# The bias's parts made four slots earlier, and scan steps moved behind the dec product and behind the turned queries

## The chip, the cores and the metric

One Trainium2 chip, all 8 NeuronCores, each running the same program on its own 16 of the 128 batches; nothing is exchanged between them. The metric is the device time in microseconds of the slowest core.

## The reference

For each batch of 256 rows by 512 features (`x`) and a context of the same shape:

- `q = layernorm(x)`; keys and values are both the context. Eight heads of width 64. Input and forget gates of each position come from `concat(q, k, v)` times small matrices (`igate`, `fgate`).
- `cs = cumsum(log_sigmoid(fgate))`; `log_D[s,t] = cs[s] - cs[t] + igate[t]` for t up to s; `D = exp(log_D - rowmax)`; `C = (q k^T / 8) * D`; `h = C v / (max(|sum C|, exp(-rowmax)) + eps)`; then a layer norm per head and a factor `out_w`. `x1 = x + h`.
- `y = fp8(layernorm(x1)) @ fp8(kernel)` scaled back, rounded to bf16, plus a bias; `out = x1 + y`.

The kernel folds the bias into the matmul: three bf16 parts of `bias / s_out` are kept in 96 rows (`b_parts`) and are multiplied by a block of 1/32 (`b_ones`) as the first matmul of each y tile.

## The kernel before

**Slots.** Every engine has an instruction list of its own, written out by hand: a prelude, and then `slot(m)` for m from -12 to 19. In its slot m an engine works on batches m-4 to m+10, so a batch passes through many slots. The same m is not the same time on each engine: the dec product (`matrix`, L1213) of batch b is in DVE's slots b and b+1, the scores that feed it (`scores`, L669) in PE's slots b-3, the exponentials (`decay`, L858) in ACT's slots b-2 and b-1. Waits are semaphores between these in-order lists, so what an engine has not reached, and all that is queued behind a waiting instruction, stands still.

**One batch.** ACT normalises the queries (`norm_apply`, L898), PE turns them (`turn_round`, L587), ACT keeps them (`keep_turned`, L845), PE sums the gates (`gates`, L602). PE writes the exponents (`arg`, L649 to L652, four quarters), ACT exponentiates each (`decay`), PE makes the scores in two halves, DVE multiplies each half by the exponentials (`matrix`). PE then makes the output of the first 128 rows (`within(b, 0)`, L703), carries the state across (`across`, L716), and makes the second (`within(b, 1)`). DVE's `carried` (L1220), `keep_heads` (L1229), `head_stats` (L1252), `normaliser` and `normaliser_clip` (L1234, L1241) and `head_centre` (L1263) follow; PE's `states` (L682) waits for `normaliser_clip` of the batch before. POOL does `head_norm` (L396), `scale_heads` (L403), `residual` (L408), `head_var` (L1534), `weigh_keys` (L1523). `quantise` (L1005) on ACT feeds `ffn` on PE (bias L749, L751), and DVE's `finish` (L1313) ends the tile.

**Groups of four.** The gate scan is made for four batches at once, for batches 0 (prelude), 4, 8 and 12. Its steps: PE `scan_rows` (L622); ACT `scan_abs`, `scan_exp`, `scan_relu`, `scan_log` (L910, L927, L922, L931); DVE `scan_sums` (L1321), `scan_a` (L1332), `scan_max` (L1339); ACT `parts_high` (L937); POOL `scan_rest` (L415); ACT `parts_middle` (L941); POOL `parts_low` (L419); then SyncE stores the parts and loads them as operands of `arg`. Groups 4, 8 and 12 have `scan_abs` in ACT's slots 0, 4 and 8, and `scan_a` and `scan_max` in DVE's slots 2, 6 and 10. `parts_high` is the last step of those ACT slots; the next slot begins with `quantise`.

**The weights.** DVE and POOL split and round the ffn weights in four pieces (`split_weights`, L363 to L365, `round_weights`, L369 to L374) during the prelude and the first slots. `bias_rows` (L1175 to L1181, seven DVE steps, each waiting for the one before) is at the end of DVE's slot 1. SyncE's list issues the load of `b_ffn` late in the prelude, and it shares the semaphore `weights_in` with the load of `w_out`.

**Keeping the clock.** `keep_clock` (L610) issues matmuls whose result nobody reads, where a slot has no other work for PE.

## Time and profile before

| | us |
|---|---|
| runs | 280.99, 281.18, 286.83 (median 281.18) |
| profiled execution, all around | 278.45 |
| its span, slowest core (core 0) | 276.6 |
| spans of the 8 cores | 270.9 to 276.6 |
| PE busy / PE weight load | 217.2 (79%) / 145.3 (53%) |
| DVE busy | 214.1 (77%) |
| ACT busy | 169.6 (61%) |
| POOL busy | 189.6 (69%) |
| DMA moved | 52.48 MB, 190 GB/s in the mean |

Busy shares are averages over the prelude (to about 52 us), the filling (to about 100 us), the steady slots and the drain. Times in rows are from the start of the span. A row's bracket gives the engine's idle time before the instruction and the instruction of another engine that ended it; "issue" means that the profile shows no releaser.

### The profile page before, as it was taken

How to read it: one execution, taken by the hardware profiler on the slowest of the kernel's cores; microseconds unless marked ns; L12 is line 12 of the kernel's file. 1: busy time of each engine (PE TensorE's matmuls, PEld its weight loads, DVE VectorE, ACT ScalarE, POOL GpSimd, SP SyncE). 2: the span in 40 equal slices, each digit the busy share in tenths (PEclk: the TensorE clock that was granted, in tenths of full speed). 3: DMA queues.
4: the chain of work that ended last, by engine and by line, in shares of the span. 5: the costliest groups of instructions: out<-in, count | busy, mean ns of one | idle time of the engine just before them, and what ended most of it. 6: DMA issues, size and time to landing. Idle time of an engine off the chain costs nothing.

```text
span 276.6 us, 10155 instructions; the slowest of 8 cores (270.9 to 276.6 us)
## 1 busy us (share of the span) xinstructions
PE 217.2 (79%) x3970; PEld 145.3 (53%) x3970; DVE 214.1 (77%) x542; ACT 169.6 (61%) x400; POOL 189.6 (69%) x170
## 2 busy tenths in 40 slices
PE   0089168699676989977989999897899999987483
PEld 0065034456464766665666676665656666644141
DVE  3436574585849799985898988799898999999952
ACT  2395663845824779676779786855666647645160
POOL 1995099889316866862698767679879798779700
PEclk9999757799959799997999999999999999999868
DMA  6979998993823384987284768736366536223024
GB/s 186 300 229 333 291 302 204 237 288 129 273 96 119 98 263 122 272 258 256 96 242 149 263 181 297 205 112 198 121 210 204 177 117 216 92 89 130 0 79 159
DMA packets 19179, 52.48 MB, mean 190 GB/s; under 512 B 3832, under 2 KB 6008, under 8 KB 19128
## 3 DMA queue, kind: packets, MB, share of 16 engines
q1 hardware_dynamic: 18608, 51.50, 59.2%
q8 instruction: 34, 0.56, 0.9%
q10 hardware_dynamic: 520, 0.28, 0.4%
q14 instruction: 17, 0.14, 0.2%
HBM read 41.72 MB, written 10.06 MB: 187 GB/s over the span
## 4 chain that ended last, share of the span: by engine, by line
PE 50%; DVE 14%; DMA 11%; issue 11%; ACT 9%; SPq 1%; ACTq 1%; POOL 1%; DVEq 0%; POOLq 0%
PE work L703 10%; PE y L751 7%; DMA x_sb<-in_x 6%; PE qk L669 6%; PE turn L587 3%; PE work L682 3%; DMA query_parts<-parts 3%; PE turn L602 3%; DMA arg_queries<-query_parts 3%; PE y L749 2%; ACT zq L1005 2%; DVE x L1263 2%; PE arg L649 2%; PE work L716 2%; PE turn L610 2%
## 5 line engine op out<-in xcount | busy, mean ns | idle before, releaser
L396 POOL TENSOR_TENSOR x<-x,h_r 128x512 f32<-128x512 f32 x30 | 32.0, 1066 | 26.9 <-DVE x L1263 17.5
L403 POOL TENSOR_TENSOR x<-x,w_out 128x512 f32<-128x512 f32 x30 | 41.7, 1389 | 2.5 <-POOL x L396 0.5
L703 PE MATMUL work<-c_first,dec 128*64 128x65 f32 x512 | 37.1, 227 | 6.1 <-issue 4.1
L703 PEld LDWEIGHTS work<-c_first,dec 128*64 128x64 f32 x512 | 33.2, 141 | 15.4 <-issue 15.4
L669 PE MATMUL qk<-qT,kT 64*64 64x128 f32 (+1 forms) x1024 | 31.4, 262 | 8.0 <-DVE dec L1213 5.7
L703 PE MATMUL work<-c_sb,dec 128*64 128x65 f32 x512 | 37.4, 227 | 0.0
L408 POOL TENSOR_TENSOR x<-x,o_sb 128x512 f32<-128x512 f32 x29 | 36.7, 1284 | 0.0
L858 ACT ACTIVATE dec<-arg 128x384 f32<-128x384 f32 x64 | 30.5, 477 | 7.4 <-PE arg L652 7.3
L669 PEld LDWEIGHTS qk<-qT,kT 64*64 64x64 f32 x1024 | 26.7, 141 | 15.0 <-issue 12.5
L703 PEld LDWEIGHTS work<-c_sb,dec 128*64 128x64 f32 x512 | 33.1, 141 | 0.2 <-issue 0.2
L1213 DVE TENSOR_TENSOR dec<-qk,dec 128x768 f32<-128x768 f32 x32 | 30.3, 947 | 3.2 <-PE qk L669 3.0
L751 PE MATMUL y<-w_ffn,zq 128*128 128x512 bf16 x112 | 29.1, 382 | 0.0
L1189 DVE BATCH_NORM_STATS2 bn<-x_sb 128x6 f32<-128x512 f32 x32 | 21.0, 683 | 9.8 <-DMA x_sb<-in_x 8.4
L1252 DVE BATCH_NORM_STATS2 bn_h<-g_sb 128x6 f32<-128x128 f32 x128 | 28.2, 282 | 0.0
L1263 DVE TENSOR_TENSOR x<-g_sb,bn_h 128x512 f32<-128x512 f32 x30 | 27.0, 900 | 0.3 <-issue 0.3
L1313 DVE SCALAR_TENSOR_TENSOR o_sb<-y,s_out,x 128x512 f32<-128x512 f32 x28 | 20.8, 743 | 5.6 <-PE y L751 5.5
L997 ACT ACTIVATE z_bf<-x,nb,r 128x512 bf16<-128x512 f32 x30 | 22.8, 806 | 3.5 <-DVE nb L1288 3.3
L872 ACT ACTIVATE g_sb<-work 128x520 f32<-128x520 f32 x16 | 9.7, 608 | 23.1 <-PE work L703 23.1
L1523 POOL TENSOR_TENSOR k_w<-c_sb,facs 128x512 f32<-128x512 f32 x16 | 17.4, 1087 | 7.4 <-ACT facs L956 6.4
L1271 DVE BATCH_NORM_STATS2 bn<-x 128x6 f32<-128x512 f32 x30 | 20.4, 682 | 1.8 <-POOL x L408 1.8
L1005 ACT ACTIVATE zq<-y,s_inv 128x1024 fp8e4<-128x1024 bf16 x15 | 16.7, 1110 | 8.0 <-PE y L730 8.0
L587 PE MATMUL qk<-ident,q_nat 128*128 128x128 f32 x12 | 3.3, 431 | 22.3 <-ACT q_nat L898 22.3
(168 smaller groups left out, 563.5 us busy)
## 6 DMA issues: line engine op xcount, KB each, us to landing
c_sb<-in_ctx SPq DMA_DIRECT2D x16, 520.0 KB, 6.2
x_sb<-in_x SPq DMA_DIRECT2D x16, 512.0 KB, 7.7
kT<-in_keys SPq DMA_DIRECT2D x16, 512.0 KB, 9.1
o_sb<-in_x SPq DMA_DIRECT2D x16, 512.0 KB, 4.4
out<-o_sb SPq DMA_DIRECT2D x15, 512.0 KB, 3.4
c_first<-in_ctx SPq DMA_DIRECT2D x32, 130.0 KB, 4.7
arg_queries<-query_parts SPq DMA_DIRECT2D x15, 144.0 KB
query_parts<-arg_queries SPq DMA_DIRECT2D x2, 576.0 KB
```

The source lines that it names most:

```text
L396: eng.tensor_tensor(h, h, h_r[:, t * NH:(t + 1) * NH].unsqueeze(2).broadcast_to([P, NH, DH]), ALU.mult).then_inc(h_normed[t].sem, 1)
L403: eng.tensor_tensor(h, h, w_out[:, :], ALU.mult).then_inc(h_scaled[t].sem, 1)
L408: eng.tensor_tensor(x1_at(b, t), x1_at(b, t), o_sb[:, b.k % OWN_RING, t, :], ALU.add).then_inc(x1_set[t].sem, 1)
L669: last = mm(out[0:Q, u, to, :] if lower else out[Q:P, u, to, :], kT[half, r, c, key * Q:(key + 1) * Q], qT[half, r, c, query * Q:(query + ...
L703: last = mm(work_ps[rows, u, c * W:(c + 1) * W], heads_dec[:, slot * Q:(slot + 1) * Q], src, start=True, stop=True)
L751: last = mm(y_bank(b, t), (zq_wide if wide_z else quantised(b))[:, c, t * P:(t + 1) * P], w_ffn[:, c, :], start=False, stop=c == C - 1)
L858: af(dec[:, b.k % 2, q, :], arg_ps[:, 0:U * HEAD], ACT.Exp).then_inc(decays[q].sem, 1)
L997: done = af(z_at(b, t), x1_at(b, t), ACT.Identity, bias=nb2[:, t:t + 1], scale=r2[:, t:t + 1])
L1005: af(quantised(b).rearrange("p c s -> p (c s)"), z_bank(b), ACT.Copy, scale=s_inv[:, 0:1], saturate=False).then_inc(z_quantised.sem, 1)
L1213: tt(mine, qk_ps[:, :, 0:U * HEAD], mine, ALU.mult).then_inc(weighted[p].sem, 1)
L1252: done = ve.bn_stats(bn_h[:, first:first + U, :].rearrange("p u k -> p (u k)"), g_sb[:, b.k % 2, t, c, 1:1 + U * DH].rearrange("p (u d) -> ...
L1263: tt(x1_at(b, t).rearrange("p (c u d) -> p c u d", c=C, u=U), g_sb[:, b.k % 2, t, :, 1:1 + U * DH].rearrange("p c (u d) -> p c u d", u=U), ...
```

## The change

1. `bias_rows` is split: its two constant steps go to the end of the DVE prelude's constants (`bias_constants`), its other five into DVE's slot -2, ahead of `norm_scale(m + 8)`. The load of `b_ffn` is issued right behind `load_first(ZERO)` and has a semaphore of its own.
2. DVE's `scan_a` and `scan_max` go from ahead of `matrix(m, 0)` to behind it and behind `keep_heads(m - 1)`.
3. On ACT, `keep_turned(m + 8, 0)` goes ahead of `scan_relu` and `scan_log` in slots that have both (slots 0 and 4); `normaliser_square` is now behind it there.
4. In the prelude, the first batch's `norm_scale` and `norm_apply` come ahead of the second batch's statistics.

```diff
@@ scale_heads
-                queue.wait_ge(weights_in, 32)
+                queue.wait_ge(weights_in, 16)
@@ sync prelude
             load_first(ZERO)
+            sp.dma_start(b_ffn[:, :], bias.partition_broadcast(P)).then_inc(bias_in, 16)
             begin_x(Batch(7))
...
             load_c(Batch(2))
-            sp.dma_start(b_ffn[:, :], bias.partition_broadcast(P)).then_inc(weights_in, 16)
             begin_x(Batch(9))
@@ scalar slot
                     scan_exp(m + 4)
+                if ahead(m + 8) and scans(m + 4):
+                    keep_turned(m + 8, 0)
+                if scans(m + 4):
                     scan_relu(m + 4)
                     scan_log(m + 4)
                 if live(m):
                     normaliser_square(m)
-                if ahead(m + 8):
+                if ahead(m + 8) and not scans(m + 4):
                     keep_turned(m + 8, 0)
@@ scalar prelude
-                if index >= 1:
+                if index == 0:
+                    for t in range(T):
+                        norm_apply(Batch(0), t)
+                if index >= 2:
                     for t in range(T):
                         norm_apply(Batch(index - 1), t)
@@ vector
+            def bias_constants():
                 step(ve.memset(b_ones[:, :], 1.0 / 32))
                 step(ve.reciprocal(s_out_inv[:, :], s_out[:, :]))
+
+            def bias_rows():
+                bias_done[0] = 2
+                dve.wait_ge(bias_in, 16)
+                val, part = v_val[0:BIAS_ROWS, :], v_tmp[0:BIAS_ROWS, :]
                 step(ts(val, b_ffn[0:BIAS_ROWS, :], s_out_inv[0:BIAS_ROWS, :], None, ALU.mult))
...
@@ vector slot
-                if scans(m + 2):
-                    scan_a(m + 2)
-                    scan_max(m + 2)
                 if live(m):
                     matrix(m, 0)
...
                 if live(m - 1):
                     keep_heads(m - 1)
+                if scans(m + 2):
+                    scan_a(m + 2)
+                    scan_max(m + 2)
+                if live(m - 1):
                     head_stats(m - 1, 0)
                     normaliser(m - 1)
+                if m.k == -2:
+                    bias_rows()
                 if ahead(m + 8):
                     norm_scale(m + 8)
...
-                if m.k == 1:
-                    dve.wait_ge(weights_in, 32)
-                    bias_rows()
@@ vector prelude
                 if index == 0:
                     gate_weights()
-                if index >= 1:
+                    norm_scale(Batch(0))
+                if index >= 2:
                     norm_scale(Batch(index - 1))
             norm_scale(Batch(GROUP - 1))
             scan_constants()
             scale_constants()
+            bias_constants()
```

## Rows read from the trace of the kernel before

**Rows 1.** The page, chain that ended last: share of the span by engine.
```profile
PE 50%; DVE 14%; DMA 11%; issue 11%; ACT 9%; SPq 1%; ACTq 1%; POOL 1%; DVEq 0%; POOLq 0%
```

**Rows 2.** Timeline of PE, 76 to 80 us: start, duration, instruction, idle before.
```profile
77.95 0.34 PE L703 MATMUL work<-c_first,dec 128*64 128x65 f32 x1 [3.49 <-issue]
```

**Rows 3.** Timeline of DVE, 44 to 96 us: first and last of seven bias steps, dec.
```profile
73.18 0.17 DVE L1175 MEMSET b_ones<- 96x128 bf16 x1
...
76.17 0.68 DVE L1181 TENSOR_TENSOR b_parts<-v_tmp,b_parts 32x512 bf16<-32x512 f32 x1
76.89 0.96 DVE L1213 TENSOR_TENSOR dec<-qk,dec 128x768 f32<-128x768 f32 x1
```

**Rows 4.** Timeline of ACT, 44 to 96 us, its slot 0.
```profile
71.32 0.73 ACT L922 ACTIVATE z_relu<-scan,b_neg 32x128 f32<-32x128 f32 x2
72.07 0.41 ACT L931 ACTIVATE z_abs<-z_abs 32x256 f32<-32x256 f32 x1
...
72.71 0.60 ACT L845 ACTIVATE qT<-turn 128x512 f32<-128x512 f32 x1
```

**Rows 5.** The chain in order of time, 60 to 100 us: start, length, instructions.
```profile
62.85 1.15 PE work L703 x32
...
77.95 2.00 PE work L703 x32
```

**Rows 6.** Timeline of PE, 119 to 129 us: two pauses.
```profile
120.31 0.60 PE L669 MATMUL qk<-qT,kT 64*64 64x64 f32 x17 [1.47 <-issue]
...
126.84 1.17 PE L622 MATMUL scan<-g_part,gsel 128*32 128x128 f32 x20 [1.84 <-issue]
```

**Rows 7.** Timeline of DVE, 44 to 96 us, its slot 2.
```profile
85.59 1.08 DVE L1339 TENSOR_TENSOR_SCAN am<-am 32x256 f32<-32x256 f32 x1
```

**Rows 8.** Timeline of PE, 86 to 91 us.
```profile
87.81 0.90 PE L669 MATMUL qk<-qT,kT 64*64 64x128 f32 x32 [2.02 <-DVE dec L1213]
...
89.61 1.11 PE L682 MATMUL work<-c_sb,k_w 128*64 128x65 f32 x16 [0.33 <-DVE h_n L1241]
```

**Rows 9.** Timeline of PE, 140 to 144 us.
```profile
141.64 0.90 PE L669 MATMUL qk<-qT,kT 64*64 64x128 f32 x32 [1.27 <-DVE dec L1213]
...
142.96 0.38 PE L749 MATMUL y<-b_parts,b_ones 96*128 96x512 bf16 x1
```

**Rows 10.** Timeline of ACT, 134 to 158 us.
```profile
140.53 0.63 ACT L937 ACTIVATE parts<-am 32x512 bf16<-32x512 f32 x1 [0.53 <-DVE am L1339]
141.07 1.09 ACT L1005 ACTIVATE zq<-y,s_inv 128x1024 fp8e4<-128x1024 bf16 x1
```

**Rows 11.** Timeline of POOL, 183 to 206 us.
```profile
189.63 1.15 POOL L415 TENSOR_TENSOR rest<-am,parts 32x512 f32<-32x512 f32 x1
```

**Rows 12.** The chain in order of time, 183 to 206 us.
```profile
193.10 0.21 POOL h_v L1534
```

**Rows 13.** Timeline of DVE, 118 to 134 us.
```profile
130.46 0.68 DVE L1321 TENSOR_TENSOR_SCAN ncs<-z_abs,z_relu 32x256 f32<-32x256 f32 x1 [3.18 <-ACT z_abs L931]
131.77 0.75 DVE L1313 SCALAR_TENSOR_TENSOR o_sb<-y,s_out,x 128x512 f32<-128x512 f32 x1 [0.63 <-PE y L751]
```

**Rows 14.** Timeline of DVE, 44 to 96 us: the first norm_scale of the slots.
```profile
48.17 0.34 DVE L1206 TENSOR_SCALAR nb<-mv,r 128x1 f32<-128x1 f32 x2 [3.46 <-ACT r L887]
```

**Rows 15.** Timeline of all engines, from 0 us: POOL and DVE side by side.
```profile
37.45 1.10 POOL L371 TENSOR_TENSOR f_tmp<-x 128x512 f32<-128x512 f32 x1
...
37.69 1.15 DVE L364 TENSOR_SCALAR g_sb<-g_sb 128x512 int32<-128x512 int32 x1
...
38.87 0.71 DVE L365 TENSOR_SCALAR g_sb<-g_sb 128x512 f32<-128x512 f32 x1
```

**Rows 16.** Timeline of all engines, 42 to 62 us.
```profile
46.58 1.92 POOL L372 TENSOR_SCALAR f_tmp<-f_tmp 128x512 f32<-128x512 f32 x1
...
49.28 1.27 POOL L374 TENSOR_TENSOR w_ffn<-g_sb 128x512 bf16<-128x512 f32 x1
...
51.58 0.30 PE L649 MATMUL arg<-arg_queries,arg_keys 112*64 112x256 bf16 x1 [0.81 <-DMA arg_queries<-query_parts]
```

More of the change, by code:

```diff
@@ L238, in build_kernel @@
         weights_split, ffn_w_set = sem("weights_split"), sem("ffn_w_set")
-        bias_set = sem("bias_set")
+        bias_set, bias_in = sem("bias_set"), sem("bias_in")
         x_stats, x_moments, x_log, x_rstd = step("x_stats"), step("x_moments"), step("x_log"), step("x_rstd")
@@ L1163, in split_weights, with step @@
                 split_e4m3fn(ve, w_ffn[:, c, :], s_inv[:, 1:2], val, mag, step)
-            def bias_rows():
-                steps = [0]
-                def step(ins):
-                    steps[0] += 1
-                    ins.then_inc(bias_set, 1)
-                    dve.wait_ge(bias_set, steps[0])
-                val, part = v_val[0:BIAS_ROWS, :], v_tmp[0:BIAS_ROWS, :]
+            bias_done = [0]
+            def step(ins):
+                bias_done[0] += 1
+                ins.then_inc(bias_set, 1)
+                dve.wait_ge(bias_set, bias_done[0])
+            def bias_constants():
                 step(ve.memset(b_ones[:, :], 1.0 / 32))
                 step(ve.reciprocal(s_out_inv[:, :], s_out[:, :]))
+            def bias_rows():
+                bias_done[0] = 2
+                dve.wait_ge(bias_in, 16)
+                val, part = v_val[0:BIAS_ROWS, :], v_tmp[0:BIAS_ROWS, :]
                 step(ts(val, b_ffn[0:BIAS_ROWS, :], s_out_inv[0:BIAS_ROWS, :], None, ALU.mult))
```

## The prediction

> **What bounds the kernel now.** I read the page's shares first: no engine is above 79% of the span, and the chain that ended last is PE for half, then DVE, DMA and ACT [rows 1]. So the engines wait for each other in turn, and a part of the change is worth what it does to the wait that ends last at its place. I then read each engine's timeline around each edit. The largest single pause of PE between 60 us and the end is 3.49 us in its slot -1 [rows 2]: `within(1, 0)` needs the second dec product of batch 1, and DVE makes that product only behind the seven bias steps at the end of its slot 1. The steps run from 73.18 to 76.85, the product from 76.89, and PE restarts at 77.95 [rows 2, 3]. In slots 2, 6 and 10 PE also waits for the dec product while DVE makes `scan_a` and `scan_max` (2.02 and 1.27 us in slots 2 and 6 [rows 8, 9]). The other cores' timelines have the same pauses.
>
> **The change part by part.** The profiled execution took 278.45 us, its span 276.6, and the median of the runs is 281.18; I sum against the profiled one and carry the difference to the median, 2.73 us above it.
>
> *Bias off slot 1.* Seven steps go, 3.67 us, and their seams [rows 3]. But on ACT `keep_turned`, 0.60 us, is now ahead of relu and log [rows 4]. ACT was free for it at 71.29; the turn was done about 0.2 later; so the log ends at about 73.3 instead of 72.48, and `scan_sums`, which DVE's product follows, is 0.8 late. The product starts at about 74.0 instead of 76.89, and PE at 75.05 instead of 77.95: **-2.9**. Behind its old pause PE ran slowly: 32 matmuls of `within` took 2.00 us against 1.15 in an undisturbed place [rows 5], and the stretch to DVE's `carried` was 4.7 us, so full speed would give 4.7 x (1 - 1.15 / 2.00) = 2.0 us more. PE's new pause would be about 1.7 us (filler ends at 73.35). After a pause of 1.47 us 17 scores took 0.60 us, full speed; after one of 1.84, 20 gate sums took 1.17 us, where 32 of the same take 1.08 in slot 0 [rows 6]. 1.7 is between them: 0 to 2.0, and I take half, **-1.0**.
>
> *The bias in slot -2.* The five steps left last 3.3 us and start at about 44.7, behind `norm_moments`; `norm_scale(6)` ran at 48.17 after 3.46 us of idle time [rows 14]. On paper they fit. But POOL rounds weights all through this window [rows 16]. A DVE step on SBUF that came during a POOL tensor_tensor ran on to that one's end and 0.3 us more: L364, behind POOL's L371, took 1.15 instead of 0.43 us; L365 during POOL's long L372 took 0.71 [rows 15]. Worked through POOL's operations in this order, the chain ends at 49.4, 1.2 us late. PE has 0.8 us before it misses anything, since its first `arg` waited for the parts' load [rows 16]. Left is 0.4, of which DVE's wait for a later x load takes some: **+0.3**. Bounds 0 and +2.3 (below). The bias load itself, 128 KB, took 7.7 us to land; issued near 25.6 it is there by 44. SyncE is past it before its next wait, for the fourth batch's queries, at 36.2; the x loads that it is moved past start 1.4 us sooner. Both at nothing: DMA is over 90% busy there either way, and if that cover is gone the cost is its 0.4 us of transfer.
>
> *`scan_a` and `scan_max` behind the product.* They last 1.8 us (0.69 and 1.08 [rows 7]). The product is earlier by that and PE's scores with it. But `normaliser_clip` keeps its place in DVE's sum, and PE's `states` waits for it already [rows 8]: that end of the gain is gone. What is late next is the parts' chain, by the product and `keep_heads`, some 1.5 us. `parts_high` stands on ACT ahead of `quantise`, and `scan_rest` and `parts_low` on POOL ahead of `head_var` and `residual`. In slot 6 the product would start near 138.75, `scan_max` end at 141.98 instead of 140.50, `quantise` at 143.6 instead of 142.16, and PE's bias matmul, which ran at 142.96 [rows 9], starts at 143.65: **0.7 lost, not 1.27 won**. POOL, 1.35 late in `head_var` and `residual`, holds ACT's `head_log` and DVE's `mix_stats`, and the loss at `carried` is **+0.9**. In slot 10 the chain itself goes through `head_var` [rows 12], which follows `scan_rest` directly on POOL [rows 11]; `quantise` is behind `parts_high` as in slot 6 [rows 10]: **+1.4**. In slot 2 there is no ffn yet; POOL's scaling comes later in the new timing and delays `head_centre` less, so **+0.5**. If these waits have more slack than I see, the edit costs 0; if PE's dec waits simply go, it brings 2.0 + 1.3 + 1.4 = 4.7. I take the cost, because every one of the queued steps has a row beside it.
>
> *`keep_turned` ahead of relu and log.* In slot 0 it is counted. In slot 4 (around 130 us) PE was slow, the turn is done at 130.5, and the scan's log is 0.9 to 1.8 us later; DVE has 0.63 us before `finish` [rows 13]. 0.3 to 1.2: **+0.6**. What it wins, PE's next turn, waited 1.12 us in slot 0 only, and there the product is late anyway. In slot 8 nothing is ahead and nothing changes.
>
> *First batch's apply earlier.* PE's first turns come at 9 instead of 13.4 us, but ACT's third apply waits for the fourth x load, as before: 0. The next x load may be issued 2.4 us sooner, behind others in its queue: 0.
>
> The sum is -2.9 - 1.0 + 0.3 + 0.5 + 0.9 + 1.4 + 0.6 = **-0.2**: 278.25 for the profiled execution, **281.0** for the median.
>
> **A rule weighed.** The rows show one DVE step held to the end of a POOL tensor_tensor, and one hardly held by L372 [rows 15]. The Trainium skill (SBUF — State Buffer, Who interferes with whom) says that a DVE cast, tensor_scalar or two-input operation on SBUF and a GpSimd operation take a shared port pair in turns, and that the second to issue fully blocks. By it, L365's 0.71 should have been longer, so the trace agrees for one kind of POOL operation and not for the other. By the rule alone the term of slot -2 would be +2.3 (rival 2), by the rows it is +0.3.
>
> **The rivals.**
> 1. *The scan edits cost nothing, and the clock holds in slot -1.* Then -2.9 - 2.0 + 0.3 = -4.6: **276.6**. For it: the pauses of PE at the product are real and the largest left [rows 8, 9]. Against it: `quantise` directly behind `parts_high` [rows 10]. If the dec waits are won too, another -4.7, 271.9.
> 2. *Slower: the bias steps are held by POOL in slot -2.* Place: DVE from 44.7. If every step is held to the end of the POOL operation that it meets, the third ends at 49.05 (L372's end, 48.50, and 0.55), the fourth at 49.5, the fifth at 51.1 (L374 ends at 50.55) [rows 16]: `norm_scale(6)` is 3.0 us late, and with PE's slack the scores are 2.3 late. It decides from 49.0 on, and if the clock falls in slot -1 as well, the sum is -2.9 + 2.3 + 3.4 = +2.8: **284.0**. The Trainium skill's rule (same page and section) is this rival, and L364's row bears it out; L365's speaks against.
> 3. *The change does not do what it says:* DVE waits in slot -2 for `bias_in`, or the product in slot 2 waits for its exponentials. The first needs a landing 10 us later than any row has, and the exponentials were done 0.5 us or more before. About 0 in either case.
>
> **How the numbers follow.** My forecast has a chance of 0.56, rival 1 0.2 (its larger form 0.04), rival 2 0.14, the third 0.06. The forecast's own bounds are 279.3 to 282.5 (clock 0 or 2.0, slot 4 0.3 or 1.2, slots 2 to 10 by half a us). The range goes from rival 1 to just short of rival 2, 276.6 to 283.5. A change of 2% is 5.6 us, about what a measurement of this kernel tells from none. Faster by it needs rival 1's larger form or rival 1 with a better clock in slot 2: 0.1. Slower by it needs rival 2 with a second scan edit gone worse: 0.05. Within: 0.85.
>
> **What would show each step.** The bias: no bias steps between `scan_sums` and the product in DVE's slot 1, and PE's pause there near 1.7 us; the clock granted behind it tells the second term. Slot -2: `norm_scale(6)` at 48.2 (free), 49.4 (mine) or 51.1 (rival 2). Scan edits: in slot 6, `quantise` about 1.4 us behind where it was against the product's slot, PE no longer waiting for dec but for `zq` before its bias matmul; POOL's `head_var` 1.3 to 1.5 later against `carried`. If PE waits for neither, rival 1 holds. What would make it all wrong: an earlier start of the slots through the loads of x, or instruction pauses like those of rows 6 falling elsewhere.

## The result and the profile after

The changed kernel takes 283.37 us in the median of its runs, the kernel before, run beside it, 279.95. The ratio is **1.0097, 95% interval 1.006 to 1.0134**: about 1% slower, where I had forecast no change to speak of (-0.2 us). The profiled execution of the changed kernel has a span of 281.2 us on its slowest core (core 3).

The page's line that answers to [rows 1], the shares of the chain that ended last:

```profile
PE 46%; DVE 20%; issue 13%; ACT 10%; DMA 4%; POOL 4%; SPq 1%; DVEq 0%; ACTq 0%; POOLq 0%
```

It tells little: DVE, POOL, ACT and "issue" have more of it, PE and DMA less. The places tell more. First the place that the change was made for, in the timeline of PE on core 3 (start, length, instruction, idle time before it and what ended that):

```profile
77.36 0.24 PE L703 MATMUL work<-c_first,dec 128*64 128x65 f32 x1 [1.69 <-DVE dec L1222]
...
85.60 0.36 PE L703 MATMUL work<-c_first,dec 128*64 128x65 f32 x1 [4.05 <-issue]
...
91.12 0.69 PE L682 MATMUL work<-c_sb,k_w 128*64 128x65 f32 x16 [0.65 <-DVE h_n L1250]
92.94 0.66 PE L587 MATMUL turn<-ident,q_nat 128*128 128x128 f32 x4 [0.97 <-ACT qT L845]
94.85 0.24 PE L703 MATMUL work<-c_first,dec 128*64 128x65 f32 x1 [0.82 <-ACT state L864]
```

The pause of [rows 2] is down from 3.49 to 1.69 us (1.69 to 1.71 on all eight cores), and the granted clock behind it is full (1.00 from 76 to 82 us, where the stretch behind the old pause, 78 to 84 us, had 0.60). But 8 us later, ahead of the second half of `within` of the same batch, stands a pause that the kernel before does not have: 4.05 us here, 0.76 to 2.96 on the other cores. Behind it the clock is 0.79 from 82 to 90 us. Three waits of 0.65, 0.97 and 0.82 us follow, where [rows 8] had 2.02 and 0.33.

The timeline of PE, core 3, at the later groups' scan steps; these answer to [rows 9], where L749 waited for nothing:

```profile
129.92 0.39 PE L749 MATMUL y<-b_parts,b_ones 96*128 96x512 bf16 x1 [0.90 <-DVE o_sb L1322]
...
140.44 0.39 PE L749 MATMUL y<-b_parts,b_ones 96*128 96x512 bf16 x1 [1.68 <-ACT zq L1005]
...
192.12 0.61 PE L749 MATMUL y<-b_parts,b_ones 96*128 96x512 bf16 x1 [2.28 <-ACT zq L1005]
```

**Where the time went.** I measure every slot by DVE's `carried`, the product that ends each batch's `across`: slot m is the interval from the start of one `carried` to the next, read in DVE's timeline of every core, and the numbers are means over the eight cores of one profiled execution (us). "Start" is the first `carried`. The experiments are told below; they stand here because all are read in the same way. (Of `e14` only cores 0 to 3 are averaged, since the other die ran at a lower granted clock in its profile.)

```
                       start  s1   s2   s3   s4   s5   s6   s7   s8   s9   s10  s11
before                  65.9 16.8 12.8 11.5 12.4 14.2 12.6 12.0 11.3 12.4 12.3 11.0
after                   67.8 12.1 16.2 11.8 11.9 14.2 13.5 11.7 12.1 13.3 14.1 11.0
e1_bias                 67.0 11.5 14.3 11.6 12.0 13.7 12.6 12.2 11.3 12.4 12.3 11.0
e2_scan                 65.7 16.6 14.3 11.7 11.8 13.6 13.1 11.3 11.9 13.0 13.9 11.0
e3_turned               65.7 17.6 13.0 11.8 12.9 14.9 12.6 12.1 11.1 12.9 12.3 11.0
e4_first                66.6 16.6 12.8 11.6 12.0 13.8 12.6 12.1 11.4 12.5 12.4 11.0
e5_bias_hold            68.5 11.6 12.3 11.4 12.2 13.3 12.9 12.1 11.2 12.5 12.3 11.0
e6_after_hold           67.3 12.1 13.5 11.6 11.9 14.7 13.3 11.4 11.7 12.8 14.1 11.0
e7_no_bias              67.3 11.5 14.9 12.1 12.2 13.9 12.7 12.1 11.4 12.9 12.1 11.0
e8_scan_parts           67.3 17.3 14.3 11.8 12.2 13.7 13.1 11.5 11.8 13.1 13.4 11.0
e9_scan_parts_pool      66.4 16.6 14.3 11.9 12.9 14.8 12.9 11.3 11.7 12.6 13.2 11.0
e10_scan_pool           66.3 16.7 14.4 11.9 12.4 13.7 13.3 11.4 11.3 12.9 13.8 11.0
e11_bias_hold_keys      67.3 11.3 13.1 11.7 11.9 13.1 12.7 12.2 11.1 12.8 12.3 11.0
e12_no_turned           67.0 11.4 16.8 11.7 11.8 13.7 13.1 11.3 11.6 12.6 14.1 11.0
e13_low_late            65.7 16.9 13.9 11.8 11.9 13.5 12.8 11.8 12.0 12.4 12.8 11.0
e14_scan_low_late       66.1 16.5 14.0 11.7 12.8 13.5 12.7 11.3 11.8 12.6 12.5 11.0
e15_bias_hold_low       66.6 11.3 14.3 11.8 11.6 13.4 13.3 11.9 12.1 13.4 12.8 11.0
```

Slot 1 won 4.7 us, and more than that was lost again: 1.9 at the start, 3.4 in slot 2, 0.9 in slot 6, 1.8 in slot 10, and 0.8 and 0.9 in slots 8 and 9. (Together these two executions are 4.4 us apart by the end of slot 10; the ratio of all runs makes it 2.7.) From slot 11 on every kernel takes the same time. Slots 3 to 5, 8 and 9 hold pauses of PE named "issue" that differ from core to core (slot 5 of the kernel before takes 12.6 to 16.1 us). So a difference of half a us there is not evidence, and in slot 5 and in the start not even one of 1 us: slot 5 is 13.7 us in `e8` and 14.8 in `e9`, which differ by one move on POOL. What is on all eight cores, or in every kernel with an edit and in none without it, is evidence.

The ratio behind each experiment below is to the kernel before, run beside it on the same chip. Different experiments ran on different chips, so two ratios differ only if their intervals do.

### The profile page after: what moved, and what is told of

It is laid out like the page before. It is cut to its first block, busy times and chain, and to the rows that moved or that the text cites. A ratio compares the mean times of both kernels' runs of the same rounds, so it can differ in the third digit from the quotient of the medians.

```text
span 281.2 us, 10156 instructions; the slowest of 8 cores (273.3 to 281.2 us)
## 1 busy us (share of the span) xinstructions
PE 219.9 (78%) x3970; PEld 144.2 (51%) x3970; DVE 214.8 (76%) x542; ACT 169.5 (60%) x400; POOL 189.2 (67%) x170
## 4 chain that ended last, share of the span: by engine, by line
PE 46%; DVE 20%; issue 13%; ACT 10%; DMA 4%; POOL 4%; SPq 1%; DVEq 0%; ACTq 0%; POOLq 0%
PE work L703 9%; PE y L751 8%; PE qk L669 5%; DMA x_sb<-in_x 4%; ACT zq L1005 3%; PE turn L587 3%; PE turn L602 2%; PE work L682 2%; PE y L749 2%; PE turn L610 2%; DVE bn L1280 2%; DVE bn L1198 2%; PE arg L649 2%; DVE o_sb L1322 2%; PE y L730 2%
## 5 line engine op out<-in xcount | busy, mean ns | idle before, releaser
L396 POOL TENSOR_TENSOR x<-x,h_r 128x512 f32<-128x512 f32 x30 | 31.3, 1042 | 23.0 <-DVE x L1272 20.1
L703 PE MATMUL work<-c_first,dec 128*64 128x65 f32 x512 | 37.1, 226 | 9.3 <-issue 4.5
L403 POOL TENSOR_TENSOR x<-x,w_out 128x512 f32<-128x512 f32 x30 | 42.4, 1414 | 2.5 <-POOL x L396 0.5
L703 PEld LDWEIGHTS work<-c_first,dec 128*64 128x64 f32 x512 | 33.1, 140 | 18.4 <-issue 18.4
L703 PE MATMUL work<-c_sb,dec 128*64 128x65 f32 x512 | 37.4, 227 | 0.0
L408 POOL TENSOR_TENSOR x<-x,o_sb 128x512 f32<-128x512 f32 x29 | 36.7, 1284 | 0.0
L703 PEld LDWEIGHTS work<-c_sb,dec 128*64 128x64 f32 x512 | 33.0, 140 | 0.6 <-issue 0.6
L751 PE MATMUL y<-w_ffn,zq 128*128 128x512 bf16 x112 | 31.8, 410 | 0.0
L669 PE MATMUL qk<-qT,kT 64*64 64x128 f32 (+1 forms) x1024 | 30.4, 256 | 1.7 <-issue 1.7
L1322 DVE SCALAR_TENSOR_TENSOR o_sb<-y,s_out,x 128x512 f32<-128x512 f32 x28 | 20.8, 743 | 12.5 <-PE y L751 12.3
L669 PEld LDWEIGHTS qk<-qT,kT 64*64 64x64 f32 x1024 | 25.4, 137 | 8.3 <-issue 5.0
L1272 DVE TENSOR_TENSOR x<-g_sb,bn_h 128x512 f32<-128x512 f32 x30 | 23.4, 780 | 0.0
L1534 POOL TENSOR_TENSOR k_w<-c_sb,facs 128x512 f32<-128x512 f32 x16 | 16.9, 1054 | 9.0 <-ACT facs L956 6.8
L898 ACT ACTIVATE q_nat<-x_sb,nb,r 128x512 f32<-128x512 f32 x26 | 20.6, 809 | 2.7 <-DVE nb L1215 2.7
```

The costliest lines, as they stand in the source:

```text
L396: eng.tensor_tensor(h, h, h_r[:, t * NH:(t + 1) * NH].unsqueeze(2).broadcast_to([P, NH, DH]), ALU.mult).then_inc(h_normed[t].sem, 1)
L403: eng.tensor_tensor(h, h, w_out[:, :], ALU.mult).then_inc(h_scaled[t].sem, 1)
L408: eng.tensor_tensor(x1_at(b, t), x1_at(b, t), o_sb[:, b.k % OWN_RING, t, :], ALU.add).then_inc(x1_set[t].sem, 1)
L669: last = mm(out[0:Q, u, to, :] if lower else out[Q:P, u, to, :], kT[half, r, c, key * Q:(key + 1) * Q], qT[half, r, c, query * Q:(query + ...
L703: last = mm(work_ps[rows, u, c * W:(c + 1) * W], heads_dec[:, slot * Q:(slot + 1) * Q], src, start=True, stop=True)
L751: last = mm(y_bank(b, t), (zq_wide if wide_z else quantised(b))[:, c, t * P:(t + 1) * P], w_ffn[:, c, :], start=False, stop=c == C - 1)
```

## Which part cost what

The change has four parts that can be made alone. Each was put into the kernel before exactly as the change has it.

**The bias alone.**

```diff
+            sp.dma_start(b_ffn[:, :], bias.partition_broadcast(P)).then_inc(bias_in, 16)
             begin_x(Batch(7))
...
+                if m.k == -2:
+                    bias_rows()
                 if ahead(m + 8):
                     norm_scale(m + 8)
...
-                if m.k == 1:
-                    dve.wait_ge(weights_in, 32)
-                    bias_rows()
```

> The bias part of the change alone, on the kernel before: its load ahead of the x loads, constants in the prelude, the five steps in slot -2. Theory A (most of what the change lost was the bias part's own): the five DVE steps and the load delay the first carried product by 1 to 2 us, slot 1 is 4.9 us shorter, and in slot 2 the second half of the within matmuls (L703) again starts 1 to 4 us late because the PE instruction fetch stands behind the data loads of 70 to 80 us: sum -0.5 to +2 us, ratio 0.998 to 1.007. Theory B (the bias part is a gain of 2 to 3 us, and the scan moves lose all of it and more): ratio 0.988 to 0.993, and no new pause of PE ahead of L703 in slot 2.

Measured: **0.9894 (0.9851 to 0.9938)**. A gain of 1.1%, as in theory B, but with the new pause of theory A: 2.47 to 4.11 us ahead of L703 on every core. Slot 1 is 5.3 us shorter, slot 2 only 1.5 longer, since PE's wait for the dec product (2.02 us in [rows 8]) and some of the others fall into the time of the new pause. So the pause is the bias part's own, and the part is still the good one of the four.

**The scan steps alone.**

```diff
-                if scans(m + 2):
-                    scan_a(m + 2)
-                    scan_max(m + 2)
                 if live(m):
                     matrix(m, 0)
...
                     keep_heads(m - 1)
+                if scans(m + 2):
+                    scan_a(m + 2)
+                    scan_max(m + 2)
```

> The DVE scan steps alone moved behind the dec product and keep_heads, as in the change, on the kernel before. Theory A: slot 6 costs 0.5 us, slot 10 1.8 us, slot 2 0.3 to 0.5 us, nothing else: +2.5 us, ratio 1.007 to 1.011. Theory B (slots 6 and 10 grew for another reason, the shifted start or loads): ratio 1.000 to 1.003.

Measured: **1.0107 (1.0048 to 1.0165)**, theory A. Slot 2 costs 1.5 us, three times what the forecast gave it; slots 6 and 10 cost 0.5 and 1.6. In slot 2 the timeline of PE, core 0, shows PE's dec wait gone and others in its place, these two among them:

```profile
88.63 0.69 PE L682 MATMUL work<-c_sb,k_w 128*64 128x65 f32 x16 [1.35 <-DVE h_n L1241]
...
90.45 0.90 PE L587 MATMUL turn<-ident,q_nat 128*128 128x128 f32 x3 [0.97 <-ACT qT L845]
```

A part of the 1.5 us is the clock. The granted clock of slot 2 is 0.82 in the mean of the cores here and 0.97 in the kernel before. On cores that had the full clock all through the slot it took 13.1 us (core 7) against 12.0 (cores 2 and 7 of the kernel before), so the waits alone are worth about 1.1.

**The turned queries alone.**

```diff
                     scan_exp(m + 4)
+                if ahead(m + 8) and scans(m + 4):
+                    keep_turned(m + 8, 0)
+                if scans(m + 4):
                     scan_relu(m + 4)
                     scan_log(m + 4)
```

> The ACT reorder alone (relu and log of a scan behind the first turned queries), on the kernel before. Theory A: the later z_log holds scan_sums, and with it the DVE o_sb that PE waits for in slot 4: 0 to +0.8 us, ratio 1.000 to 1.003. Theory B (it also lets PE turn the next batch sooner in the scan slots): ratio 0.996 to 0.999.

Measured: **1.009 (1.0055 to 1.0126)**, worse than both theories. The timeline of DVE, core 0, in slot 1:

```profile
72.15 0.68 DVE L1324 TENSOR_TENSOR_SCAN ncs<-z_abs,z_relu 32x256 f32<-32x256 f32 x1 [1.79 <-ACT z_abs L931]
```

In the kernel before this instruction waited 0.99 us. The scan's log is 0.8 us later on ACT, `scan_sums` with it, and behind it on DVE's list stand the bias and the dec product. PE's pause there is 5.49 us on every core, where before 1.12 (for `qT`) and 3.50 add up to 4.62: the reorder takes away the wait for `qT` and pays 0.87 more than that. Slot 1 grows by 0.8 us. In slot 5 PE waits 0.8 or 0.9 us for `o_sb` ahead of L749 on every core. Its mean grows by 0.7 us, which is within the scatter, but the shortest cores tell the same: in the three kernels with the reorder (this one, the changed one and `e6_after_hold`) no core has a slot 5 under 13.2 us, and of the fourteen without it all but two have a core with 12.6. So this wait costs about 0.6 us. The other us of the ratio stands in slots 4 and 9, where pauses are scattered, and is not explained.

**The first batch's scale and apply alone.**

```diff
                 if index == 0:
                     gate_weights()
-                if index >= 1:
+                    norm_scale(Batch(0))
+                if index >= 2:
                     norm_scale(Batch(index - 1))
```

> The scale and apply of the first batch alone put ahead of the second batch's moments and logs, on the kernel before. Theory A: nothing of it reaches slot -2, as the prelude is later bound by the parts store and load: ratio 0.999 to 1.001. Theory B: it shifts the start of the first carried product, in either direction, by up to 1 us: ratio 0.997 or 1.003.

Measured: **1.004 (1.0003 to 1.0076)**. ACT's first apply starts at 8.0 us instead of 11.4 (means over the cores), as meant, but the first group's `parts_high` on ACT starts at 32.2 instead of 31.2. The start is 0.7 us later. Neither is proof: kernels without this edit have `parts_high` at 30.9 to 32.3 and start at 65.7 to 68.5. The interval leaves out 1, if only just, and both theories reach into it; that the edit brings nothing is as much as this shows.

The four effects add up: -1.06, +1.07, +0.9 and +0.4 per cent make +1.3, and the whole change measures +0.97, within the intervals. **The changed kernel without the ACT reorder** is the same question from the other end:

> The changed kernel without its ACT reorder. Theory A (with the reorder scan_sums on DVE waits 1.79 us for z_abs instead of 0.99, and the dec product of slot 1 behind it): slot 1 falls from 12.0 to 11.3 us, slot 4 loses PE's wait for o_sb (0.8 to 0.9 us), ratio to the kernel before 1.002 to 1.006 against 1.010 of the whole change. Theory B (the reorder costs nothing beside the other parts): slot 1 stays 12.0 us, ratio 1.008 to 1.012.

Measured: **1.0048 (1.0008 to 1.0088)**. Slot 1 is 11.4 us on average, and of L749's three waits the one for `o_sb` is gone in slot 5 on all cores. Theory A by its ratio, but its interval overlaps that of the whole change (from 1.006), and the 0.7 us won in slot 1 came back: slot 2 is 16.8 instead of 16.2 us, with the new pause at 2.19 to 3.56 us.

## The new pause in slot 2

```profile
q1 hardware_dynamic: 34, 0.12, 58.2%
q14 instruction: 1, 0.01, 3.9%
```

```profile
q1 hardware_dynamic: 13, 0.04, 18.3%
q8 instruction: 1, 0.02, 13.8%
```

Take for each core how long after its `carried` product of batch 1 the packet's half us begins, and put PE's pause beside it (core 4, 7, 0, 2, 5, 6, 1, 3):

```
packet after carried  -0.5  0.1  0.4  0.5  1.2  1.4  1.7  2.7
pause of PE           0.76 1.31 2.13 1.58 2.95 2.69 2.96 4.05
```

The pause is the lateness of the packet and 1.1 to 1.8 us. In the kernel before, core 0, the burst ends at 78.0 and the packet moves at 78.5; PE has then only begun the first half of `within` [rows 2, 5], because the bias held it, and reaches the place 5 us later. On all eight cores of that kernel the packet moves 1.5 us or more ahead of the `carried` product. So my theory was: q8 carries PE's instructions, and PE now comes to the end of those that it holds while the next block stands behind the loads of the sync queue (2.3 MB moved from 74.5 to 83.5 us). To test it, one wait holds two of these loads (512 KB each) a little longer.

```diff
+                if m.k == 2:
+                    sp.wait_ge(*carried_over.of(Batch(1)))
                 if live(m - 1):
                     load_own(m - 1)
                 if live(m + 7):
                     load_keys(m + 7)
```

> The bias part alone, and the two 512 KB loads of slot 2 (the residual x of batch 1 and the keys of batch 9) held on the sync queue until the carried product of batch 1 is done. Theory F (the instruction fetch of PE stands behind the data loads; with the bias part alone its packet left at the end of the burst and PE went on 2.3 to 2.8 us later): the burst ends 3 to 4 us sooner, and the pause of PE ahead of L703 in slot 2 (2.5 to 4.1 us) falls below 0.7 us on every core; ratio to the kernel before 0.980 to 0.988, against 0.989 of the bias part alone. Rival G (the pause belongs to something on PE or DVE at that point, not to the loads): the pause stays at 2.5 to 4.1 us, ratio 0.987 to 0.993.

Measured: **0.9835 (0.977 to 0.99)**. The sync queue's timeline, core 1, shows the two held loads:

```profile
75.13 0.41 SPq L444 DMA_DIRECT2D arg_queries<-query_parts  x1
81.50 0.36 SPq L465 DMA_DIRECT2D o_sb<-in_x  x1
81.90 0.43 SPq L481 DMA_DIRECT2D kT<-in_keys  x1
```

In `e1_bias` the same two went out at 74.95 and 75.39 on this core, the packet moved at 82.0 beside 76% of data, and PE paused 4.11 us. Here the DMA view of the half us from 80.0 has the packet alone, and the timeline of PE shows what is left of the pause:

```profile
q8 instruction: 1, 0.02, 11.2%
```

```profile
82.82 0.27 PE L705 MATMUL work<-c_first,dec 128*64 128x65 f32 x1 [0.82 <-issue]
```

(L705 is the L703 of the other kernels.) On four cores there is no pause over 0.4 us, on the others 0.49 to 0.82. Slot 2 goes from 14.3 to 12.3 us, and its granted clock from 0.91 to 1.00. Theory F's number of 0.7 was met on six cores of eight; rival G falls. The gain in the total is less certain: the interval overlaps that of `e1_bias` (0.9851 to 0.9938), and the start was 1.5 us later.

> The changed kernel with the same two loads held. Theory F: the pause ahead of L703 in slot 2 (0.8 to 4.1 us) goes, the interval from the second to the third carried product falls from 16.2 to about 14 us, ratio to the kernel before 1.000 to 1.005 instead of 1.010. Rival G: pause and ratio stay.

Measured: **1.0006 (0.9963 to 1.005)**. No pause over 0.4 us is left at that place on any core, slot 2 falls from 16.2 to 13.5. Against 1.0097 (1.006 to 1.0134) of the changed kernel the late packet is worth about 1% of it, just clear of both intervals.

> The bias part alone, with only the keys of batch 9 (512 KB, one of the two held loads) held until the carried product of batch 1. Theory F (the fetch leaves at the end of the burst of loads): the burst ends about 1.7 us sooner than with none held, and the pause ahead of L703 in slot 2 is about 1 to 2 us, between the 3.1 us with none held and the 0.4 us with both; ratio 0.983 to 0.989. Rival: all or nothing, 0 to 0.8 or 2.5 to 4.1 us.

Measured: **0.9831 (0.9783 to 0.988)**. With one load held the pause is 0.76 to 1.92 us on seven cores and 3.84 on the eighth, and slot 2 is 13.1 us, between 14.3 and 12.3: more data ahead of the packet, more pause. On the eighth core the packet moves 2.5 us behind `carried`, as without a hold; why is open. In time it is as good as holding both. Either is **1.7% faster than the kernel before** and 2.6% faster than the changed one (0.9831 / 1.0097 = 0.974).

## What the bias steps cost where they are now

> The kernel before with the bias left out altogether: no load of it, its parts set to zero in the prelude (so the bias is not added). Theory A (the load and the five steps in slot -2 cost the 1.1 us by which the first carried product comes later with the bias part alone): the first carried product at 65.9 us as before, slot 1 11.3 us, slot 2 with its pause ahead of L703 as in the bias part alone; ratio 0.984 to 0.988. Theory B (that 1.1 us is scatter between executions): ratio 0.989 as with the bias part moved.

Measured: **0.9894 (0.9841 to 0.9947)**, the same ratio as with the bias moved. The bias is not added in this kernel, and yet it starts no sooner (67.3 us against 67.0 of `e1_bias`), so nothing shows that the five steps beside POOL or the 128 KB delay the start. Theory B: moved as it is, the bias costs nothing that can be measured. The pause in slot 2 is there as well (2.47 to 4.39 us), as it must be if it comes from PE being early.

That leaves the start. Kernels with the bias taken from slot 1 started at 66.6 to 68.5 us, the others at 65.7 to 67.3, and the kernel without any bias is among the late ones. What they share are two or three short DVE steps in the prelude and a shifted order of loads; which of these it is, or whether half of it is scatter between executions, stays open.

## Why slots 6 and 10 grew

The forecast had two causes queued together: on ACT `quantise` behind `parts_high`, which PE's L749 waits for, and on POOL `scan_rest` and `parts_low` ahead of `head_var` and `residual`. The first was taken away:

```diff
                     quantise(m - 2)
+                if scans(m + 3):
+                    parts_high(m + 3)
                 if live(m + 1):
                     decay(m + 1, 3)
-                if scans(m + 3):
-                    parts_middle(m + 3)
...
                     normaliser_square(m)
+                if scans(m + 3):
+                    parts_middle(m + 3)
...
-                if scans(m + 4):
-                    parts_high(m + 4)
```

> The DVE scan steps moved as in the change, and on ACT the first of the parts (which waits for the scan maximum) put behind the quantised z instead of ahead of it, the middle part behind the square of the normaliser. Theory A (slots 6 and 10 grew because the quantised z waits on ACT's queue behind the parts): PE's wait for it ahead of L749 (1.67 and 2.28 us) falls under 0.5 us, slots 6 and 10 are back within 0.3 us of before, ratio 0.999 to 1.005. Theory B (the late head_var behind the parts on POOL sets these slots): the wait for zq goes but slot 10 stays over 13 us; ratio 1.006 to 1.011.

Measured: **1.0106 (1.0017 to 1.0195)**. The wait for `zq` ahead of L749 is down to 0.18 us in slot 10 and under 0.3 in slot 6; PE waits 0.48 us for `h_n` and 1.2 us for the state (L864) in slot 10 instead, and the slots are still 13.1 and 13.4 us: theory B. So what was the wait of 2.28 us worth? In the mean 0.5 us of slot 10 and nothing of slot 6, but the mean hides two kinds of cores. The timeline of PE in `e2_scan`, first core 0, then core 1:

```profile
187.10 0.39 PE L749 MATMUL y<-b_parts,b_ones 96*128 96x512 bf16 x1 [2.28 <-ACT zq L1005]
187.32 1.03 PE L751 MATMUL y<-w_ffn,zq 128*128 128x512 bf16 x4
...
189.47 0.39 PE L749 MATMUL y<-b_parts,b_ones 96*128 96x512 bf16 x1 [2.28 <-ACT zq L1005]
189.69 1.78 PE L751 MATMUL y<-w_ffn,zq 128*128 128x512 bf16 x4
```

The wait is the same, but behind it core 1 ran the same four matmuls at the lower clock (granted 0.50 from 190 to 193 us) and core 0 at the full one. Slot 10 follows the granted clock on every core:

| slot 10, granted clock | 1.00 | 0.88 | 0.78 |
|---|---|---|---|
| kernel before (no wait for `zq`) | 12.3 us, eight cores | | |
| `e8_scan_parts` (no such wait) | 13.2 to 13.4 us, eight cores | | |
| `e2_scan` | 13.4 us, four cores | 14.1 us, three cores | 15.5 us, one core |
| changed kernel | 13.4 us, two cores | 14.1 or 14.2 us, five cores | 15.5 us, one core |

So the wait itself costs nothing, as long as the clock stays; where the clock falls behind it, it costs 0.7 or 2.1 us, and which core it falls on is not shown. Slot 6 is alike: 13.1 us at the full clock, and 14.5 on the two cores of the changed kernel where it was 0.88. What is on all cores is 0.5 us in slot 6 and 1.1 in slot 10. The timeline of POOL of `e8_scan_parts`, core 0, in slot 10:

```profile
180.75 1.04 POOL L396 TENSOR_TENSOR x<-x,h_r 128x512 f32<-128x512 f32 x1 [1.75 <-DVE x L1263]
181.88 1.60 POOL L403 TENSOR_TENSOR x<-x,w_out 128x512 f32<-128x512 f32 x1
183.44 1.04 POOL L396 TENSOR_TENSOR x<-x,h_r 128x512 f32<-128x512 f32 x1
185.88 1.15 POOL L415 TENSOR_TENSOR rest<-am,parts 32x512 f32<-32x512 f32 x1 [1.40 <-ACT parts L937]
187.00 1.26 POOL L403 TENSOR_TENSOR x<-x,w_out 128x512 f32<-128x512 f32 x1
188.23 1.15 POOL L419 TENSOR_TENSOR parts<-rest,parts 32x512 bf16<-32x512 f32 x1
189.34 0.21 POOL L1535 TENSOR_TENSOR h_v<-h_n,bn_h 128x16 f32<-128x16 f32 x1
189.52 2.49 POOL L408 TENSOR_TENSOR x<-x,o_sb 128x512 f32<-128x512 f32 x2
...
194.28 1.04 POOL L396 TENSOR_TENSOR x<-x,h_r 128x512 f32<-128x512 f32 x1 [1.26 <-DVE x L1263]
```

and DVE's, where the statistics wait for what POOL has just added:

```profile
190.81 0.69 DVE L1271 BATCH_NORM_STATS2 bn<-x 128x6 f32<-128x512 f32 x1 [2.13 <-POOL x L408]
```

This is a loop: POOL scales the heads, adds the residual, DVE takes the statistics of it, centres the next heads, and POOL starts again. From the first L396 to the next slot's it took 13.53 us (180.75 to 194.28). In the kernel before, core 0, POOL has no break in the same stretch from the first instruction to the residual and `weigh_keys`, and then the same wait of 1.26 us for DVE (L415 and L1534 in between are those of [rows 11, 12]):

```profile
185.56 1.04 POOL L396 TENSOR_TENSOR x<-x,h_r 128x512 f32<-128x512 f32 x1 [1.20 <-DVE x L1263]
186.68 1.60 POOL L403 TENSOR_TENSOR x<-x,w_out 128x512 f32<-128x512 f32 x1
188.25 1.42 POOL L396 TENSOR_TENSOR x<-x,h_r 128x512 f32<-128x512 f32 x1
...
190.75 1.26 POOL L403 TENSOR_TENSOR x<-x,w_out 128x512 f32<-128x512 f32 x1
191.98 1.15 POOL L419 TENSOR_TENSOR parts<-rest,parts 32x512 bf16<-32x512 f32 x1
...
193.28 2.49 POOL L408 TENSOR_TENSOR x<-x,o_sb 128x512 f32<-128x512 f32 x2
195.74 1.03 POOL L1523 TENSOR_TENSOR k_w<-c_sb,facs 128x512 f32<-128x512 f32 x1
198.03 1.04 POOL L396 TENSOR_TENSOR x<-x,h_r 128x512 f32<-128x512 f32 x1 [1.26 <-DVE x L1263]
```

198.03 - 185.56 = 12.47. The later scan maximum puts a wait of 1.40 us into it, and the second L396 is 0.38 shorter: 12.47 + 1.40 - 0.38 = 13.49, against 13.53 measured. The next kernels move the wait about. First L415 goes behind the second L403, so that 1.26 us of work fill the wait:

```diff
-                if scans(m + 12):
-                    scan_rest(pool, pl, m + 12)
                 if live(m + 9) and live(m + 8):
                     scale_heads(pool, pl, m + 8, 1)
+                if scans(m + 12):
+                    scan_rest(pool, pl, m + 12)
```

> The DVE scan steps moved as in the change, the parts on ACT behind the quantised z, and on POOL scan_rest (L415) put behind the second scale_heads (L403, 1.26 us) instead of ahead of it. Theory P (in slot 10 POOL is busy without a break, and the later scan maximum makes it wait 1.40 us for the parts ahead of L415, which is what lengthens slots 6 and 10): that wait falls under 0.3 us, slot 6 back to 12.6 to 12.8 us and slot 10 to 12.2 to 12.6 us, ratio 0.998 to 1.004. Rival H (the two scan steps between keep_heads and h_n on DVE set the slots): they stay at 13.1 and 13.4 us or more, ratio 1.006 to 1.012.

> The DVE scan steps moved as in the change and only the POOL reorder added; on ACT the quantised z stays behind the parts. Theory P: PE still waits 1.7 and 2.3 us for the quantised z ahead of L749, yet slots 6 and 10 come back to within 0.4 us of before, since that wait lies beside POOL's work: ratio 0.999 to 1.006. Rival Z (the quantised z sets the slots too, as forecast): slots 6 and 10 stay over 13 us.

Measured: **1.011 (1.0064 to 1.0157)** and **1.0138 (1.0072 to 1.0204)**. Neither theory P's times nor its ratios came. In `e9` L415 no longer waits, but L403 beside the scan steps is 1.65 us long, and the next wait is behind it. POOL, core 1:

```profile
190.63 1.65 POOL L403 TENSOR_TENSOR x<-x,w_out 128x512 f32<-128x512 f32 x1
192.25 1.15 POOL L415 TENSOR_TENSOR rest<-am,parts 32x512 f32<-32x512 f32 x1
194.14 1.15 POOL L419 TENSOR_TENSOR parts<-rest,parts 32x512 bf16<-32x512 f32 x1 [0.74 <-ACT parts L941]
195.25 0.21 POOL L1535 TENSOR_TENSOR h_v<-h_n,bn_h 128x16 f32<-128x16 f32 x1
```

12.47 - 0.38 + 0.39 + 0.74 = 13.22; the stretch took 13.35 (186.83 to 200.18), and slot 10 is 13.2 us on all cores. `e10`, where PE still waits 2.28 us for `zq`, has 13.2 on the four cores with the full clock, 14.1 on the three with 0.88 and 15.4 on the one with 0.78: again it is by the clock that this wait counts. To tell POOL's chain from DVE's own steps `parts_low` was then taken from ahead of `head_var`:

```diff
-                if scans(m + 12):
-                    parts_low(pool, pl, m + 12)
                 if live(m + 9):
                     head_var(m + 9)
                 if live(m + 8):
                     residual(pool, pl, m + 8, 0)
+                if scans(m + 12):
+                    parts_low(pool, pl, m + 12)
```

> The scan steps moved on DVE as in the change, the parts on ACT behind the quantised z, scan_rest on POOL behind the second scale_heads, and now parts_low behind the residual as well. Theory P: without parts_low and its wait of 0.74 us the chain on POOL is 1.9 us shorter, slot 10 falls from 13.2 to 11.5 to 12.3 us and slot 6 from 12.9 to 12.3 to 12.6 us; ratio 1.000 to 1.005. Rival H: slot 10 stays 13.2 us, ratio 1.009 to 1.013.

> The kernel before with only one move on POOL: parts_low (L419, 1.15 us) behind the first residual (L408) instead of ahead of head_var. Theory P (in slots 6 and 10 the chain head norm, rest, low part, head_var, residual on POOL, then the statistics on DVE, sets the slot): DVE's wait of 0.72 us for POOL's x ahead of the statistics goes and slot 10 falls from 12.3 to 11.4 to 11.7 us, slot 6 by up to 0.3 us; ratio 0.994 to 0.998. Rival H (DVE's own steps set the slot): slot 10 stays 12.3 us, ratio 0.999 to 1.002.

Measured: **1.0094 (1.0052 to 1.0135)** and **1.0106 (1.0042 to 1.0171)**. In `e14`, with the scan steps where the change has them, slot 6 is 12.7 and slot 10 12.4 to 12.5 us on every core, as in the kernel before (12.6 and 12.3). POOL, core 1, from the first L396 at 179.24 to the next at 191.83:

```profile
184.66 1.15 POOL L415 TENSOR_TENSOR rest<-am,parts 32x512 f32<-32x512 f32 x1
185.78 0.22 POOL L1535 TENSOR_TENSOR h_v<-h_n,bn_h 128x16 f32<-128x16 f32 x1
185.96 1.27 POOL L408 TENSOR_TENSOR x<-x,o_sb 128x512 f32<-128x512 f32 x1
187.19 1.15 POOL L419 TENSOR_TENSOR parts<-rest,parts 32x512 bf16<-32x512 f32 x1
188.32 1.26 POOL L408 TENSOR_TENSOR x<-x,o_sb 128x512 f32<-128x512 f32 x1
```

No wait is left in it, and DVE's steps are the same as in `e8`: for slots 6 and 10 rival H falls, though the ratio is the one that it gave. But it got there otherwise than I wrote. `parts_low` did not leave the chain: the second L408 belongs to the next slot's first call and still stands behind it, and DVE waits for that one. The edit only removed the wait. Where there was none, it made one. `e13`, POOL, core 0:

```profile
187.27 0.23 POOL L1534 TENSOR_TENSOR h_v<-h_n,bn_h 128x16 f32<-128x16 f32 x1 [0.46 <-DVE bn_h L1252]
```

and slot 10 is 12.8 us, 12.3 + 0.46; the ratio is outside what either theory gave. So in five kernels the loop of slot 10 takes 12.1 to 12.6 us and the wait inside POOL's chain: 0, 1.40, 0.74, 0 and 0.46 us.

Slot 2 of `e13` is the same fault, larger. The same two instructions there, first POOL, then DVE, core 0:

```profile
90.27 0.23 POOL L1534 TENSOR_TENSOR h_v<-h_n,bn_h 128x16 f32<-128x16 f32 x1 [1.21 <-DVE bn_h L1252]
...
94.11 0.69 DVE L1271 BATCH_NORM_STATS2 bn<-x 128x6 f32<-128x512 f32 x1 [1.65 <-POOL x L408]
```

In the kernel before these waits are under 0.1 and 0.54 us. They are like this on all eight cores of `e13` (1.13 to 1.21 us and 1.64 or 1.65), and slot 2 is 1.1 us longer: `parts_low` no longer fills POOL's wait for DVE, and stands between the two halves of the residual instead, the second of which DVE waits for.

The total of `e14` did not come back with these two slots. Its slot 2 is 1.2 us longer than before, no shorter than in the other kernels with the scan edit; the other differences, 0.4 or 0.5 us in slots 4 and 8, are of the size of the scatter, and what else keeps the ratio up is open.

> The bias part alone with the keys of batch 9 held, and parts_low behind the residual on POOL. If the gains add up under theory P, the ratio to the kernel before is that of the bias part with the keys held (0.983) less 0.2 to 0.5 per cent: 0.978 to 0.982. If rival H holds, 0.983 as without the POOL move.

Measured: **0.9956 (0.9905 to 1.0007)**, a miss. The POOL move costs 0.5 us in slot 10 here too, and slot 2 is 14.3 us instead of 13.1. It is the same cost as in `e13`: L1534 waits 1.1 us or more for DVE and DVE 1.65 us for the residual, on every core. The kernel to keep is `e11_bias_hold_keys` or `e5_bias_hold`.

## The prediction, step by step

- **Bias off slot 1 (-2.9): right.** The pause is 1.69 us; 1.7 was forecast. The 0.8 us that the ACT reorder takes of it were in the sum, and `e3_turned` and `e12_no_turned` show them (0.8 and 0.7 us).
- **The clock there (-1.0): mis-sized.** The granted clock stayed at the higher level on all cores, so the bound of 2.0 was near the value: slot 1 is 4.7 us shorter, not 3.9. But the new pause of slot 2 took a part of it back: the granted clock of slot 2 is 0.88 in the mean of the cores, against 0.97 in the kernel before.
- **Slot 2 (+0.5): the step that failed.** It measured +3.4. The wait that was left out is PE's pause for the late instruction packet behind the loads: 2.7 of the 3.4 us go when two loads are held (`e6_after_hold`), and 1.5 us come with the bias part alone (`e1_bias`). I had written at the end that instruction pauses falling elsewhere would make it all wrong, and had given them no term and no chance. None of my rows is of the DMA queues there, though the trace of the kernel before has both: DMA at 90% and more until 77.5 us, the packet behind it, and PE 5 us from needing it. The scan edit is the smaller part. Alone it costs 1.5 us (`e2_scan`), of which about 1.1 without the clock, where I had put the late `h_n` down as the end of a gain: it is a new wait of 1.35 us and more behind it. In the changed kernel with the packet in time 0.7 us are left of it. The two do not add up, since waits stand beside each other.
- **The bias in slot -2 (+0.3): right as far as it is its own.** `e7_no_bias` and `e1_bias` are equal. On core 0 of the changed kernel `norm_scale` came at 49.6, where I had 49.4. The start, which this term was to give, measured +1.9 in one pair of executions. Other kernels scatter by over 1 us there, so how much of it is real, and from what, is open.
- **Slot 6 (+0.9) and slot 10 (+1.4): size near, cause half right.** They measured +0.9 and +1.8, alone (`e2_scan`) +0.5 and +1.6. Both queued steps were named. On all cores POOL's wait ahead of L415, which I had as "late in `head_var`", makes +0.5 and +1.1. PE's wait for `zq` came as forecast (1.68 and 2.28 us), but not as an addend of 0.7: it costs nothing at the full clock and 0.7 us or more where the clock falls. That the means agree with the forecast is in part luck. That POOL has no slack in slot 10 could be read before: its lines there follow each other without a bracket.
- **The turned queries in slot 4 (+0.6): right.** The wait came (0.79 to 0.90 us, in the slot that the table calls 5) and costs about 0.6 by the shortest cores. In the means of the slot (14.2 us both) the scattered pauses hide it.
- **The loads and the rivals.** The bias load cost nothing that was measured, as forecast. Rival 1 (276.6) is refuted by the scan edits. Rival 2 named the right direction, but its mechanism is not what lost the time: on core 0 the last bias step ended at 49.6, not 51.1, and with no bias at all (`e7_no_bias`) the start and the ratio are those of `e1_bias`.
- **The bounds.** By the parts that it names, the upper one is 281.0 + 1.0 + 0.6 + 0.5 = 283.1, not 282.5.

The largest miss, 2.9 us, is in one slot, and was covered there by a neighbour: as long as PE waited 3.5 us for the bias, the packet was in time. Smaller ones partly cancel: slot 1 won 0.8 us more than forecast, slot 10 lost 0.4 more.

## What to carry to other kernels

Before taking away a long wait, look at what arrives during it: instruction blocks, loads and a later scan had all been hidden by this one, and 3.4 of the 4.7 us won came back as new waits one slot on. If an engine is to run earlier through a stretch where the DMA queues are full, move or hold a load that is not urgent; here one wait on the sync queue was worth 1% of the changed kernel, and 2.0 us of slot 2 on top of the bias (0.6% in the ratio, which is within the noise). The longest wait on the busiest engine need not be the one that counts, and it can count by the clock behind it alone: look at the granted clock of each core before pricing it. Then find the engine that has no gap from one slot to the next, here POOL, and put nothing that waits into its list.

## What the runs showed of the hardware

An instruction block, 16 KB on a queue of its own, can move late when data loads fill the DMA engines, and PE then stands still for up to 4.4 us (`e7_no_bias`). That the block is PE's is concluded from the pause, which follows it wherever it is late and goes where it is in time. From the half us in which it moves to PE's next instruction it was 2.3 to 2.9 us on the eight cores of the changed kernel. The Trainium skill (DMA: Bandwidth & Descriptors, Queues, rings and completion order) says that each DMA engine takes its queue rows in turn, a packet at a time. By that rule a single packet on a row of its own would hardly wait for the rest of a burst of 7 us or more. The trace does not show when a block is asked for, so it cannot refute the rule; but in `e1_bias`, `e11_bias_hold_keys` and `e5_bias_hold` the packet and the pause moved with the amount of data loads ahead of it, and for planning that decides.

A pause of PE of the same length is followed by the lower clock on some cores and not on others: with the wait of 2.28 us on all eight cores of `e2_scan`, the granted clock of slot 10 was 1.00 on four, 0.88 on three and 0.78 on one, and the slot 13.4, 14.1 and 15.5 us long.

A DVE scan of 32 x 256 in slot 10 took 1.03 us beside two POOL multiplications (the second of them 1.42 instead of 1.04 us) and 0.68 us in `e8_scan_parts`, where POOL stood still beside it; so the moved scan did give about 0.35 us back on each engine. The Trainium skill has the rule of a port that the two share, the second to issue being fully blocked, which the prediction weighed (SBUF — State Buffer, Who interferes with whom). The row agrees with it in that DVE and POOL lengthen each other; which held which is not to be read from it.
